# Expert feed-forward of a two-layer block: tiles in pairs on one weight load, three weight buffers, first tiles ahead of the last routing

## The diff under test

The plan now has four kinds of slots: 7 pairs (512 rows, two tiles of 256 with one expert) that the counts after seven segments guarantee, 2 more pairs, 7 single tiles of 256 rows and 21 of 128 rows. That is again 46 tiles and 71 units, in 37 groups; a group loads its weights once. Three weight buffers take the place of two, in memory that the last segment no longer uses. The order is fixed by `AFTER`: pairs first, then pairs or singles with one to three of the 128-row tiles behind each, and three singles last. The first 7 pairs are planned in the last segment (`plan_ahead`), the rows and weights of the first group are loaded there, and TensorE and ScalarE do the hidden layer of tiles 0 and 1 around the last layer norm. The remaining slots are planned while the tiles already run (`plan_rest`). The copy of `acc_d` to the output comes after the last tile of 128 rows, with three tiles left.

```diff
-FULLS = -(-(2 * B * L - E1 * (T1 - 1)) // T1)
-HALVES = (2 * B * L + E1 * (P - 1)) // P - 2 * FULLS
-TILES1 = FULLS + HALVES
-
-
-SEQ = [FULLS + n for n in range(HALVES)] + list(range(FULLS))
-SPAN = [2 if slot < FULLS else 1 for slot in SEQ]
-DIRECT = HALVES
+ROWS1 = 2 * B * L
+
+
+def certain(size, left):
+
+    return -(-(left - E1 * (size - 1)) // size)
+
+
+EARLY1 = certain(2 * T1, ROWS1 - 2 * NT)
+TWICE = certain(2 * T1, ROWS1)
+SINGLE = certain(T1, ROWS1 - 2 * T1 * TWICE)
+HALVES = (ROWS1 - 2 * T1 * TWICE - T1 * SINGLE + E1 * (P - 1)) // P
+LISTS = ((EARLY1, 2 * T1), (TWICE - EARLY1, 2 * T1), (SINGLE, T1), (HALVES, P))
+TILES1 = sum(n for n, _ in LISTS)
+
+
+AFTER = (0, 0, 2, 2, 2, 2, 3, 3, 3, 1, 1, 1, 1, 0, 0, 0)
+assert len(AFTER) == TWICE + SINGLE and sum(AFTER) == HALVES
+NEXT_HALF = itertools.count(TWICE + SINGLE)
+GROUPS = [slot for t, n in enumerate(AFTER) for slot in (t, *itertools.islice(NEXT_HALF, n))]
+assert sorted(GROUPS) == list(range(TILES1))
+TILES = [(g, part) for g, slot in enumerate(GROUPS) for part in range(2 if slot < TWICE else 1)]
+ENDS = [n + 1 == len(TILES) or TILES[n + 1][0] != g for n, (g, _) in enumerate(TILES)]
+SPAN = [2 if GROUPS[g] < TWICE + SINGLE else 1 for g, _ in TILES]
+NTILES = len(TILES)
+DIRECT = NTILES - SPAN[::-1].index(1)
 ROWBUF = 4
+WBUF = 3
...
+MOST = (2 * B * L // T1 // 4, 2 * B * L // T1 // 4, ROWS1 // T1 - 2 * TWICE, ROWS1 // P - 4 * TWICE - 2 * SINGLE)
...
-        w1, o = carve(o, [P, 2, 2, SLOT])
-        w2, o = carve(o, [P, 2, 2, SLOT])
-        b1, o = carve(o, [P, 2, HT1])
-        b2, o = carve(o, [P, 2, D])
-        h_rows, o = carve(o, [P, ROWBUF, 2, HW])
+        hid1, o = carve(o, [P, 2, HT1, T1])
         h_cols, o = carve(o, [P, 2, KC, T1])
-        hid1, o = carve(o, [P, 2, HT1, T1])
-        y_rows, o = carve(o, [P, 2, 2, D])
+        w1_, o = carve(o, [P, 2, SLOT])
+        w2_, o = carve(o, [P, 2, SLOT])
+        h_rows_, o = carve(o, [P, ROWBUF - 2, 2, HW])
+        assert o <= 12288
+        y_rows, o = carve(13312, [P, 2, 2, D])
         zeros, o = carve(o, [P, HW])
-        row_at, o = carve(o, [P, 2, 2])
-        share, o = carve(o, [P, 2, 2])
-        match, o = carve(o, [P, TILES1])
-        num, o = carve(o, [P, 4, TILES1])
-        done_, o = carve(o, [P, TILES1, E1])
-        units, o = carve(o, [P, UNITS])
-        over, o = carve(o, [P, E1, UNITS - 1])
-        upto, o = carve(o, [P, 2, E1, E1])
-        per, o = carve(o, [P, 12, E1])
+        NA_flat = NA[:, :, :, :, :].rearrange("p x h b t -> p x (h b t)")
+        w1 = [NA_flat[:, 0].rearrange("p (n c) -> p n c", n=2), w1_, ring[:, 0:2]]
+        w2 = [NA_flat[:, 1].rearrange("p (n c) -> p n c", n=2), w2_, ring[:, 2:4]]
+        h_rows = [keys[:, i * 2 * HW:(i + 1) * 2 * HW].rearrange("p (j d) -> p j d", j=2) for i in range(2)]
+        h_rows += [h_rows_[:, i] for i in range(ROWBUF - 2)]
+        Qc_flat = Qc[:, :, :, :].rearrange("p k b t -> p (k b t)")
+        b1 = [Qc_flat[:, i * HT1:(i + 1) * HT1] for i in range(WBUF)]
+        b2 = [Qc_flat[:, P + i * D:P + (i + 1) * D] for i in range(WBUF)]
...
+            def load_w1(g):
+                e = sp.value_load(plan_i[0:1, 0, GROUPS[g]:GROUPS[g] + 1], min_val=0, max_val=E1 - 1)
+                both = ins["w_ring"][bass.ds(e * 4 + EXPERT_AT, 2)]
+                sp.dma_start(w1[g % WBUF], both.rearrange("n p c -> p n c")).then_inc(*up16(w1_in[g % WBUF]))
+                sp.dma_start(b1[g % WBUF], ins["cols"][:, bass.ds(e * HT1 + COLS["b1"][0], HT1)])\
+                    .then_inc(*up16(w1_in[g % WBUF]))
+
+            def load_w2(g):
+                e = sp.value_load(plan_i[0:1, 0, GROUPS[g]:GROUPS[g] + 1], min_val=0, max_val=E1 - 1)
+                both = ins["w_ring"][bass.ds(e * 4 + EXPERT_AT + 2, 2)]
+                sp.dma_start(w2[g % WBUF], both.rearrange("n p c -> p n c")).then_inc(*up16(w2_in[g % WBUF]))
+                sp.dma_start(b2[g % WBUF], ins["b2"][bass.ds(e, 1)].rearrange("a d -> (a d)").partition_broadcast(P))\
+                    .then_inc(*up16(w2_in[g % WBUF]))
+
+            def load_rows(i):
+                g, part = TILES[i]
+                r = sp.value_load(plan_i[0:1, 1, GROUPS[g]:GROUPS[g] + 1], min_val=0, max_val=E1 * REGION)
+                n = SPAN[i]
+                sp.dma_start(h_rows[i % ROWBUF][:, 0:n],
+                             h_d[bass.ds(r + part * T1, n * P)].rearrange("(j p) d -> p j d", p=P))\
+                    .then_inc(*up16(rows_in[i % ROWBUF]))
...
+                if rest and not nxt:
+                    sp.wait_ge(plan_ok.handle, 1)
+                    sp.wait_ge(h_out.handle, h_out.base(seg))
+                    load_w1(0)
+                    for i in range(2):
+                        load_rows(i)
+                    load_w2(0)
...
-            sp.wait_ge(started.handle, 4 * TURNS + 4)
-            sp.wait_ge(plan_ok.handle, 1)
-            load_w1(0)
-            load_w2(0)
+            for g in range(1, WBUF):
+                load_w1(g)
+                if g == 1:
+                    for i in range(2, ROWBUF):
+                        load_rows(i)
+                load_w2(g)
+            sp.wait_ge(plan_ok.handle, 2)
             sp.wait_ge(h_out.handle, h_out.base(NSEG))
             for e in range(E1):
                 r = sp.value_load(pad_i[0:1, e:e + 1], min_val=0, max_val=E1 * REGION - P)
                 sp.dma_start(h_d[bass.ds(r, P)], zeros).then_inc(*up16(zero_out))
             sp.dma_start(h_d[E1 * REGION:E1 * REGION + P], zeros).then_inc(*up16(zero_out))
-            load_w1(1)
-            load_w2(1)
-            sp.wait_ge(zero_out.handle, 16 * (E1 + 1))
-            for i in range(ROWBUF - 1):
-                load_rows(i)
-            for i in range(TILES1):
-                if i == 0:
-                    load_rows(ROWBUF - 1)
-                else:
+            for i, (g, _) in enumerate(TILES):
+                if i:
                     sp.wait_ge(y_ok.handle, i)
-                    if i + ROWBUF - 1 < TILES1:
-                        load_rows(i + ROWBUF - 1)
-                    if i + 1 < TILES1 and i >= 1:
-                        load_w2(i + 1)
+                if i + ROWBUF - 1 == SPAN.index(1):
+                    sp.wait_ge(zero_out.handle, 16 * (E1 + 1))
+                if i and i + ROWBUF - 1 < NTILES:
+                    load_rows(i + ROWBUF - 1)
+                if i and ENDS[i - 1] and TILES[i - 1][0] + WBUF < TILES1:
+                    load_w2(TILES[i - 1][0] + WBUF)
                 if i == DIRECT:
                     sp.wait_ge(y_out[0].handle, 16 * sum(SPAN[0:DIRECT:2]))
                     sp.wait_ge(y_out[1].handle, 16 * sum(SPAN[1:DIRECT:2]))
                     sp.wait_ge(x_out.handle, x_out.base(NSEG))
                     sp.dma_start(out_rows, acc_d[0:B * L]).then_inc(out_ready.handle, 16)
-                if i + 2 < TILES1:
+                if ENDS[i] and g + WBUF < TILES1:
                     sp.wait_ge(hid1_ok.handle, 4 * (i + 1))
-                    load_w1(i + 2)
+                    load_w1(g + WBUF)
...
+            def gelu_tile(i):
+
+                g = TILES[i][0]
+                for pair in range(HT1 // 2):
+                    act.wait_ge(h1_mm.handle, 4 * i + pair + 1)
+                    if i >= 2:
+                        act.wait_ge(down_mm.handle, i - 1)
+                    for half in range(2):
+                        t = 2 * pair + half
+                        ins_ = act.activation(hid1[:, i % 2, t, 0:SPAN[i] * P], bank[2 + pair][:, half * T1:half * T1 + SPAN[i] * P],
+                                              ACT.Gelu, bias=b1[g % WBUF][:, t:t + 1])
+                    ins_.then_inc(*up(hid1_ok))
...
                     norm_root(3)
+                    if not nxt:
+                        gelu_tile(0)
...
                     norm_modulate(3, 1, 2)
+                    if not nxt:
+                        gelu_tile(1)
...
+            left, begin, count, ends, less, taken, first_row, jump = [per[:, i] for i in range(8)]
+            def assign(slot, n, size, most):
+
+                whole = size > P
+                unit = sizes[:, 0:most]
+                fits = over[:, :, 0:most]
+                done = done_[:, 0:n]
+                plan_step(dve.tensor_scalar(unit, tile_no[:, whole:most + whole], float(size), None, ALU.mult))
+                plan_step(dve.tensor_tensor(fits, left.unsqueeze(2).to_broadcast([P, E1, most]),
+                                            unit.unsqueeze(1).to_broadcast([P, E1, most]), ALU.is_ge if whole else ALU.is_gt))
+                plan_step(dve.tensor_reduce(count, fits, AX.X, ALU.add))
+                plan_step(dve.tensor_tensor(upto[:, 1], upto[:, 0], count.unsqueeze(1).to_broadcast([P, E1, E1]), ALU.mult))
+                plan_step(dve.tensor_reduce(ends, upto[:, 1], AX.X, ALU.add))
+                plan_step(dve.tensor_tensor(less, ends, count, ALU.subtract))
```

(147 more changed lines are left out.)

87 lines of the change are left out of this document (19 added, 68 removed).

## What the kernel has to compute

```python
def _L1_ffn_ref(x, uzman_embeddings, W1, b1, W2, b2, onbellek_durumu):
    ...
    tokens = x.reshape(-1, D)
    global_idx, weights = _route(tokens, uzman_embeddings, onbellek_durumu)   # TOP_K = 2 of E = 8
    h = jnp.einsum('nd,edh->enh', tokens, W1) + b1[:, None, :]
    h = jax.nn.gelu(h, approximate=False)
    out_all = jnp.einsum('enh,ehd->end', h, W2) + b2[:, None, :]
    out_sel = out_all[global_idx, jnp.arange(N)[:, None]]
    out = jnp.sum(weights[..., None] * out_sel, axis=1)
...
    x = x + ga * _L1_attn_ref(h, ...)
    h = _layernorm(x, axis=-1) * (1 + cb) + sb
    x = x + gb * _L1_ffn_ref(h, ...)
```

## The kernel as it stood

| | before |
|---|---|
| device time, median of 3 | 3398.45 us (3397.02 to 3399.81) |
| the profiled execution | 3402.84 us, its span 3401.1 us |
| TensorE matmul busy | 2615.6 us (77%) |
| VectorE busy | 1759.1 us (52%) |
| ScalarE busy | 1202.0 us (35%) |
| granted TensorE clock, mean | 0.832 |
| last layer norm of the last segment turned on TensorE | from 2698.35 us |
| plan ready (last write to `plan_i`) | 2734.24 us |
| first matmul of an expert tile | 2760.06 us |
| expert tiles on TensorE | 2760 to 3390 us |

### Its profile

The page is one execution under the profiler, slowest core; times in us unless marked ns, Lnnn a source line. Parts: engine busy times, 40 slices in busy tenths (PEclk is TensorE's granted clock), DMA queues, the critical chain, the costliest instruction groups (busy, mean ns, idle before and its releaser), DMA issues.

```text
span 3401.1 us, 78002 instructions
## 1 busy us (share of the span) xinstructions
PE 2615.6 (77%) x33890; PEld 1936.5 (57%) x33890; DVE 1759.1 (52%) x3974; ACT 1202.0 (35%) x2396; POOL 609.8 (18%) x621
## 2 busy tenths in 40 slices
PE   3458878877896888788787969886687646779998
PEld 3244556456645655575466456555544546668887
DVE  4554766485658556765856585566439421111111
ACT  0322454255326333642553263335125412212221
POOL 0003300600060034006100600340010011102222
PEclk8667987888697979768986979797688768889999
DMA  2122201411130132013112301320110067667665
GB/s 78 32 64 57 51 2 55 103 20 45 49 77 9 45 76 57 2 46 100 33 45 50 76 9 45 75 51 2 57 63 2 7 206 235 207 232 213 199 202 152
DMA packets 230150, 266.00 MB, mean 78 GB/s; under 512 B 148064, under 2 KB 175600, under 8 KB 227440
## 3 DMA queue, kind: packets, MB, share of 16 engines
q1 hardware_dynamic: 214464, 234.79, 24.0%
q0 software_dynamic: 15344, 26.22, 3.2%
HBM read 211.41 MB, written 53.76 MB: 78 GB/s over the span
## 4 chain that ended last, share of the span: by engine, by line
PE 57%; DVE 19%; ACT 9%; DMA 7%; issue 5%; SPq 2%; POOL 0%; DVEq 0%; ACTq 0%
PE banks L1964 19%; DMA arena<-in_cols 6%; PE banks L2489 6%; PE banks L2508 4%; PE banks L2279 4%; PE banks L2196 3%; PE banks L2299 2%; PE banks L2304 2%; DVE hT L1530 2%; PE banks L2231 2%; PE banks L2066 1%; PE banks L2038 1%; PE banks L2107 1%; ACT arena L895 1%; ACT ring L895 1%
## 5 line engine op out<-in xcount | busy, mean ns | idle before, releaser
L2489 PE MATMUL banks<-arena 128*128 128x256 f32 (+1 forms) x1472 | 282.8, 357 | 88.3 <-DMA arena<-in_cols 88.2
L1873 POOL DMA_INDIRECT h_d<-h_tok,pos_now x64 | 66.0, 1031 | 1453.4 <-DVE pos_now L1715 1436.4
L2489 PEld LDWEIGHTS banks<-arena 128*128 128x128 f32 x1472 | 252.0, 213 | 120.0 <-DMA arena<-in_cols 98.0
L1082 ACT ACTIVATE arena<-banks,arena 128x256 f32<-128x256 f32 (+1 forms) x368 | 136.3, 421 | 520.3 <-PE banks L2489 520.3
L1964 PE MATMUL banks<-hT,ring 128*128 128x512 f32 x640 | 297.8, 622 | 7.8 <-DVE arena L1380 7.8
L2279 PE MATMUL banks<-arena 32*32 32x64 f32 (+2 forms) x6144 | 185.6, 294 | 144.5 <-ACT arena L906 64.5
L2279 PEld LDWEIGHTS banks<-arena 32*32 32x32 f32 (+2 forms) x6144 | 165.0, 175 | 182.2 <-issue 103.3
L2508 PE MATMUL banks<-arena 128*128 128x256 f32 x1136 | 252.6, 379 | 0.0
L2279 PE MATMUL banks<-arena,xn 32*32 32x64 f32 (+2 forms) x6144 | 166.3, 289 | 109.8 <-DVE xn L1538 58.6
L1964 PE MATMUL banks<-arena,ring 128*128 128x512 f32 x512 | 224.0, 595 | 6.2 <-ACT arena L852 6.2
L2508 PEld LDWEIGHTS banks<-arena 128*128 128x128 f32 x1136 | 212.4, 190 | 27.1
(11 more groups left out here) (364 smaller groups left out, 4827.6 us busy)
## 6 DMA issues: line engine op xcount, KB each, us to landing
arena<-in_w_ring SPq DMA_DIRECT2D x92, 1024.0 KB, 7.3
ring<-in_w_ring SPq DMA_DIRECT2D x104, 512.0 KB, 4.3
arena<-h_d SPq DMA_DIRECT2D x25, 516.0 KB, 4.0
n_d<-NA SPq DMA_DIRECT2D x8, 1024.0 KB, 3.9
arena<-n_d SPq DMA_DIRECT2D x16, 512.0 KB, 8.1
u_d<-arena SPq DMA_DIRECT2D x8, 1024.0 KB, 3.9
NA<-u_d SPq DMA_DIRECT2D x32, 256.0 KB, 5.6
arena<-in_b SPq DMA_DIRECT2D x46, 128.0 KB, 8.0
```

The costliest lines, as they stand in the source:

```text
L1082: ins_ = act.activation(hid1[:, i % 2, t, 0:SPAN[i] * P], bank[pair][:, half * T1:half * T1 + SPAN[i] * P], ACT.Gelu, bias=b1[:, i % 2, t: ...
L2489: i_ = mm(bank[t // 2][:, (t % 2) * T1:(t % 2) * T1 + n], w1[:, i % 2, t // 4, at_:at_ + P], h_cols[:, i % 2, k, 0:n], start=(k == 0), sto ...
```

## Expected

The prediction took DMA to limit the 128-row tiles and TensorE the last 256-row tiles. Start 2748 + 550 of tiles - 15 done ahead = 3283, plus 11 tail and 1.5 between span and time, gave 3296 us, range 3266 to 3330.

## Timing with the edit

The kernel now needs 4.6% less time.

| | before | after |
|---|---|---|
| device time, median | 3399.13 us (3397.02 to 3416.17, 4 runs) | 3246.94 us (3243.83 to 3250.81, 4 runs) |
| ratio | | 0.9542, 95% interval 0.951 to 0.9575 |
| the profiled execution | 3402.84 us, span 3401.1 | 3245.7 us, span 3243.9 |
| last segment's rows stored (`acc_d<-X`) | 2694.40 us | 2690.08 us |
| from there to the end of the span | 706.7 us | 553.8 us |

The kernel is 152 us faster. Nearly all of it lies behind the last segment: the span from the last store of the segment to the end shrank by 152.9 us. The store itself comes 4 us earlier, which is no more than this point moved between kernels with the same work ahead of it (2685 to 2698 us in five profiles with the early plan, 2680 to 2694 us in three without).

The account below looks back on a forecast made before the run.

Parts of the forecast that it names:

- The limit that the prediction saw for the tiles of 128 rows: While the 21 tiles of 128 rows run, each waits for its weights, with DMA moving 222 GB/s.
- the price of a unit of 128 rows: Expert tiles: 3.6 us down, 3.65 us hidden, about 7.5 us with turning at full clock; 535 us for 71 units.
- the start of the tiles: First layer down of an expert tile: expected at 2748 us, not 2756, after routing slipping to about 2740.
- the remaining 116 MB: Expert tiles: some 116 MB to move in about 520 us, or 223 GB/s, no less than DMA gave as the limit.
- 15 us of waits: Expert tiles: allowance for TensorE's waits on top of 535 us of work, giving 550 us.
- the tightest stretch: Expert tiles: a single with one half-size tile behind it leaves DMA the least time; no separate size given.
- Shared weights and mixed order: Expert tiles: 1 MB weight loads fall from 92 to 74, and 128-row tiles stand behind pairs, giving DMA time.
- slip by 15 us: Around the last layer norm TensorE is free only some 7 us, so routing moves to about 2740 us.
- 8 us for the rows and weights of the second group: Before the first layer down: these cost about 8 us more, putting the start at 2748 us.
- the prediction had 535: From the start at 2748 to TensorE's end near 3283 us: 550 us less 15 us of hidden layer done ahead.
- the tail: After TensorE's end near 3283 us: 11 us, as before the change.

## Review

### Why the prediction was wrong

The direction was right; the size was not. The forecast was 3296 us with a range from 3266 to 3330, and the kernel took 3247 us, a gain of 152 us instead of 103. Three steps failed. The limit that the prediction saw for the tiles of 128 rows was none. In its sum the price of a unit of 128 rows was 26 us too high over the 71 units, and the start of the tiles was put 25 us too late; these two terms make nearly all of the miss.

**What bounds the small tiles.** The prediction took the 222 GB/s in the stretch of 128-row tiles for what DMA gives when it is the limit, and so held the remaining 116 MB against that rate. This step failed, and with it the picture of what the change repairs. Those 222 GB/s were a mean of bursts of 300 to 416 GB/s and of pauses of some 5 us. DMA was idle since nothing had been asked of it: with two weight buffers the queue asked for the next first weight 7.7 us after its buffer was free, behind a wait for VectorE's work on another tile, and the load then needed 9.7 us. A third buffer alone, in the kernel before and with all its 92 loads, took the time from 3407 to 3303 us, and DMA then moved 332 GB/s. Taken out of the kernel after the change, it cost 101 us (3247 to 3348). This is the main cause of the outcome: about 100 of the 152 us come from weights that are asked for a tile earlier. It is when and in what order the queue asks, and not the room as such, that counts: in the kernel after the change, with two buffers and only the ask moved ahead in the queue, it took 3251 us.

The Trainium skill, "Perfetto Trace Analysis", section "Optimization Strategy", says that "consistent bubbles" on the engine that should be saturated can mean that buffers for the next tile are missing. The 22 waits of before, 88.2 us in all and up to 11.1 us each, became 11 waits of 11.3 us with a third buffer, which agrees; that an earlier ask in the kernel after the change removes 80.8 us of such waits as well shows that the buffer count was only one way to the same end.

**The waits that were left.** From that wrong limit the prediction allowed 15 us of waits and called the tiles of 256 rows with one tile of 128 rows behind each the tightest stretch. Measured were 2.5 us of waits for weights and 5.3 for rows, and in that stretch TensorE was busy throughout while DMA gave 273 GB/s. In the sum this is 7 us.

**Shared weights and mixed order.** Both were counted on as what gives DMA its time. With sharing undone the kernel took 3257 us, 10 us more, and 13.9 of its 18.9 us of waits for weights were a single wait for a load that stood in the queue behind the zero rows, which bytes do not explain. With all 21 small tiles side by side it took 3245 us, no difference. With the third buffer there, neither was needed for much. The same section of the Trainium skill says that performance may be improved by interleaving regimes with different limits. Here it brought nothing that the runs resolve, as DMA at 314 GB/s all but kept up with the small tiles even side by side (8.7 us of waits).

**The cost of a unit.** 7.5 us per 128 rows, 535 us over 71 units, were read from sums of busy time, with the hidden layer taken from the 256-row tiles, whose matmuls were nearly at the full clock (387 ns against 379). So the price already left out nearly all of the slower clock that the 128-row tiles had behind their waits. The kernel after the change has 536 us by the same kind of sum. But such sums count some time twice: in the trace the last matmuls of a block still count as running when those of the next have begun. Neighbouring blocks of the kernel after show it (start, duration):

```profile
2775.10 7.07 PE L2581 MATMUL banks<-arena 128*128 128x256 f32 x32
2782.01 7.07 PE L2027 MATMUL banks<-arena,ring 128*128 128x256 f32 x32
2788.92 0.38 PE L2013 MATMUL banks<-consts,arena 128*128 128x128 f32 x2
2789.14 7.07 PE L2581 MATMUL banks<-ring,arena 128*128 128x256 f32 x32
2796.05 3.73 PE L2027 MATMUL banks<-arena,NA 128*128 128x128 f32 x32
```

A block of two units lasts 7.07 us and starts 6.91 us before the next. From start to start a unit costs 3.46 us down, 3.46 to 3.57 hidden and 0.22 turning; over the 71 units that is 509 us, 26 less than the prediction's 535. Of these the overlap of 0.16 us at each of 138 blocks is 22; the rest is about what those 387 ns still held of the slower clock. The clock matters for the gain over the kernel before: its hidden matmuls of 128-row tiles took 6.0 us right behind a wait of 7.1 us and 3.73 us otherwise, and between that kernel and the same with a third buffer the busy time of the tiles' matmuls fell from 558.9 to 535.7 us.

**The start.** The prediction let the routing slip by 15 us and added 8 us for the rows and weights of the second group. The slip was 4.9 us: from the last segment's store to the end of the last routing matmul it is 32.3 us, where it was 27.4. The first hidden layer fell into the idle time of the layer norm. Behind it the routing's first 16 matmuls of 128x8 took 1.85 us and not 3.58, and with the early work undone they took 3.58 us again; the granted clock over the routing's matmuls was 0.63 and not 0.50. From the first to the last of them it is 15.1 us where it was 18.5, which paid for a part of what had been put in. And the second group's loads were issued from 2691 us, ahead of the routing, since the queue no longer waits for all engines to be through with the last segment before it loads. So the first layer down came at 2723 instead of 2748 us. With the early start undone the kernel took 3271 us, so it is worth 24 us, about a sixth of the gain.

**The sum.** From the first layer down to the last matmul 506 us passed, where the prediction had 535 (26 less for the units, 7 less for waits, and some 3 more, as blocks behind the first waits ran below the full clock); the start was 25 us early (of them 4 us ahead of the change's reach); the tail was 15 us and not 11. The copy of the accumulated rows now comes three tiles before the end and GpSimd waited 19 us for it, up to 3221 us; that this made the tail longer was not tested. -29 - 25 + 4 = -50 us, which is the miss of 49 us within the rounding. The wrong limit weighs little in this sum, 7 us, since the prediction had allowed only 15 us for it; it weighs much in what the prediction held responsible for the gain. Of the whole gain of 152 us, the third buffer is some 100, the tiles done ahead 24, sharing up to 10, the order nothing; effects of parts taken out one by one need not add up. Some 18 us are left; 15 us shorter from the last store to the first tile in the kernel with a late start (50.4 against 65.7 us) would explain most of them, but this part was read from traces and not run by itself.

### What to carry to other kernels

A mean GB/s below the peak, in a stretch where the compute engine waits for DMA, says nothing of a limit until it is cut into slices shorter than one transfer: here 400 GB/s and 0 in turn meant that the loads were asked for too late. Then compare three moments for one load, when its buffer came free, when it was issued and when it was used; what stood between the first two in the issuing queue here was a wait for something else, and to move the issue ahead of it did as much as another buffer. When a unit is priced for a stage without waits, take it from the starts of neighbouring blocks at the full clock, not from sums of busy time, in which overlapping ends count twice (22 of 535 us here).

### What the runs showed of the hardware

- One core's DMA moved 332 GB/s over 100 us (third buffer alone, 1 MB loads with row loads and indirect adds between them), with 2.5 us slices up to 413 GB/s. The Trainium skill, "DMA: Bandwidth & Descriptors", section "Measured (HBM→SBUF, 128 partitions, SWDGE, issued from GpSimd)", has 341 GB/s for one 1 MB transfer. No run here measured a single transfer by itself; the sustained rate of this mix is near that figure.
- A 1 MB load took hardly longer on a full DMA than on a part-idle one: from 2800 to 3000 us in the median 7.5 to 7.7 us from issue to landing with the small tiles together, where the core moved 318 GB/s, and 6.4 to 7.9 us, by buffer, in the mixed order at 220 GB/s. The 4 KB bias issued behind a first weight landed after 9.0 to 9.6 us in the median there, and after 5.9 us in the kernel with the early ask, in which no other load stands right ahead of that weight.
- The waits of before cost TensorE 23 us beside the 88 us in which it stood, through the lower granted clock behind them (32 matmuls in 6.0 us behind a wait of 7.1 us, 3.73 us otherwise). Filling the layer norm's gap with a hidden layer halved the time of the 16 matmuls behind it (3.58 to 1.85 us).
- Sums of busy time over groups of matmuls are longer than the time they fill: each of 138 blocks of the tiles lasts 0.16 us longer in the trace than it holds up the next (7.07 us long, 6.91 us apart), 22 us together.
- The point at which the last segment's rows are stored lay between 2685 and 2698 us in the five profiles that share the early plan and all other work ahead of it. Single traces should be compared from such a point on, not from the start.
